# Position tiles of 128 in place of 112 in an agent-attention block on eight cores

## The chip, the cores and the metric

The kernel runs on the 8 cores of one Trainium2 chip. The batch of 32 images is split by image, so each core works on 4 images and no core talks to another. The metric is the device time of the slowest core, in microseconds. All arithmetic is in float32.

## The reference

`x` is (32, 256, 56, 56). Each image is normalised in 32 groups of channels, goes through an agent-attention block, and is added to its own input. With N = 3136 positions, 8 heads of 32 channels and 49 agents:

```python
q = group_norm(conv1x1(x, q_w)); k = group_norm(conv1x1(x, k_w)); v = group_norm(conv1x1(x, v_w))
at = q.reshape(B, C, 7, 8, 7, 8).mean(axis=(3, 5))                  # 49 agents: pooled q
agent_attn = softmax(einsum('bhad,bhnd->bhan', at * scale, kh) + pb1 + pb2)   # over the 3136 positions
agent_v = einsum('bhan,bhnd->bhad', agent_attn, vh)
q_attn = softmax(einsum('bhnd,bhad->bhna', qh * scale, at) + ab1 + ab2)       # over the 49 agents
xo = einsum('bhna,bhad->bhnd', q_attn, agent_v) + depthwise3x3(v)
out = x + group_norm(conv1x1(xo, p_w))
```

The four bias terms are large tables, (8, 49, 3136) for each of the two score matrices.

## The kernel before

**Layout and tiles.** Channels lie on the partitions, in 2 halves of 128. The 3136 positions of an image are cut in two ways. A chunk is 8 image rows, 448 positions, and there are 7. Where positions have to lie on the partitions (the stationary side of a matmul, or the result of a turn, which is a transpose on TensorE), a chunk is cut into SUBS = 4 tiles of SUB = 112 positions, 28 in an image.

**Programs.** Each engine has a program of its own, written by hand in a fixed order, and the engines meet in semaphores that count (`Count`). There is no planner. PE below is TensorE, DVE VectorE, ACT ScalarE, POOL GpSimd; SP issues nearly all transfers.

**An image, in the order of PE's program.**
1. The convolutions of q and k (`conv`, L1242), 4 matmuls a chunk each. PSUM banks are copied out by ACT (L666) and measured by DVE (L859).
2. `turn_v` (L1263): v turned tile by tile, 14 banks of 4 tiles; ACT copies a bank out (L685). The last four of these banks stand between the agent scores.
3. Group 0, then group 1, of 4 heads each. `agent_scores` (L1314, 448 columns), DVE adds the bias and takes the maximum (L1065); ACT takes the exponential (L716); `turn_weights` (L1324) turns the weights of a pair of heads and a chunk, 4 tiles into one bank; ACT (L726) and DVE (L1084) copy the bank out; `agent_sums` (L1338) multiplies by v. Among these stand the query scores of chunks 0 and 1.
4. The main loop, over chunks c = 0 to 6: `turn_query(c)` (L1387) turns the query weights of chunk c; `query_scores(c + 2)` (L1285); the depthwise convolution on PE (L1406), whose rows of v come by a transfer from DRAM; `attend(c)` (L1426); `project(c - 1)` and the next image's v (L1242).

The query weights of a chunk pass through every engine before PE can turn them: PE scores (L1285), DVE adds the bias (L992, two score banks, each of 2 tiles and 4 heads), DVE maxima (L1011), POOL subtracts them (`shift`, L603), ACT exponential (L731), DVE sums and reciprocal (L1111, L1112), POOL multiplies (`scale`, L609), PE turns (L1387), ACT copies into P2 (L815). POOL also adds nine shifted products of the depthwise convolution for chunks 2, 4 and 6 (L629), with products made by ACT (L791).

**Buffers.** T2 holds the query scores of two chunks. P2 holds the turned query weights in two slots of one chunk. The agent scores of a pair of heads and a chunk (a unit) have 16 slots of 448 in the tensor A, four of them in the second half of T2. The query bias is made once, stored in DRAM, and loaded for each chunk (L486) into `sb_bias`.

**Prologue.** The bias tables are made by matmuls (L1233, one for a tile) that ACT copies out (L659). After 24 of the 28 tiles ACT normalises half of the first x (L656), on which the first convolution waits.

## Time and profile before

| what | value |
|---|---|
| median of 2 runs | 884.48 us (883.29 to 885.68) |
| the profiled execution | 886.54 us |
| its span, slowest core (core 1) | 884.8 us |
| spans of the 8 cores | 873.9 to 884.8 us |
| PE busy | 791.0 us (89%) |
| DVE busy | 628.9 us (71%) |
| ACT busy | 470.5 us (53%) |
| POOL busy | 390.1 us (44%) |
| DMA | mean 163 GB/s |

The span runs from the first to the last instruction of the slowest core; the execution's own time is 1.74 us more. The clock that TensorE was granted is 0.975 of full speed on this core. The first image runs to about 315 us, the second to about 520, the third to about 723. A share of busy time is a mean over stages that are bound by different engines, so it is read by stage.

### The profile page before, as it was taken

The page shows a single profiled execution, that of the slowest core. Times are in us where ns is not written, and L with a number is a line of the kernel's source. Part 1 is how long each engine was busy: PE and PEld are TensorE (multiplying, and loading weights), DVE is VectorE, ACT ScalarE, POOL GpSimd, SP SyncE. Part 2 cuts the span into 40 slices and gives each one's busy share as a digit, 9 for nine tenths or more (in the row PEclk, how much of TensorE's full clock was granted, in tenths as well). Part 3 has the DMA queues.
Part 4 walks back from the last instruction along what each step waited for, and adds up shares of the span by engine and source line. Part 5 has one row for each costly group of instructions (what it writes and reads, how often), then busy time and mean ns, then how long its engine had stood idle before and what let it go on. Part 6 is the DMA issues. An engine that isn't in the chain of part 4 may idle for free.

```text
span 884.8 us, 16940 instructions; the slowest of 8 cores (873.9 to 884.8 us)
## 1 busy us (share of the span) xinstructions
PE 791.0 (89%) x6544; PEld 432.2 (49%) x6544; DVE 628.9 (71%) x1505; ACT 470.5 (53%) x873; POOL 390.1 (44%) x225
## 2 busy tenths in 40 slices
PE   7699888888999998888999999898899998898991
PEld 3355446544445455644545454654445544664540
DVE  5998677598439867679628877669726977757635
ACT  5433357456537246746735445666644535646654
POOL 0542201386914601266942620358761630148870
PEclk9799999899999999999999999999999999999995
DMA  8848654574605686485432598374632579357513
GB/s 257 294 159 301 207 185 133 133 173 106 178 1 169 186 259 188 124 190 127 106 103 84 186 248 269 116 185 102 157 105 76 174 205 284 123 144 172 127 33 145
DMA packets 64992, 144.14 MB, mean 163 GB/s; under 512 B 6080, under 2 KB 55488, under 8 KB 63760
## 3 DMA queue, kind: packets, MB, share of 16 engines
q1 hardware_dynamic: 64912, 143.05, 57.0%
q8 instruction: 53, 0.87, 0.4%
q14 instruction: 27, 0.22, 0.1%
HBM read 105.54 MB, written 37.49 MB: 162 GB/s over the span
## 4 chain that ended last, share of the span: by engine, by line
PE 57%; DVE 20%; ACT 9%; DMA 5%; POOL 4%; issue 4%; SPq 0%; ACTq 0%; DVEq 0%; POOLq 0%
PE conv L1242 32%; PE sum L1406 6%; DMA sb_bias<-query_bias_table 4%; PE turn L1324 4%; ACT sb_scores L716 4%; PE turn L1387 3%; POOL sb_scores L609 2%; PE score L1314 2%; DVE sb_scores L992 2%; DVE sb_query_sums L1111 2%; DVE sb_chunk_stats_of_x L859 2%; PE conv L1338 2%; PE sum L1314 2%; PE score L1285 2%; DVE sb_chunk_stats L859 1%
## 5 line engine op out<-in xcount | busy, mean ns | idle before, releaser
L1242 PE MATMUL conv<-sb_x_norm,sb_weights 128*128 128x448 f32 x672 | 260.1, 544 | 1.3 <-ACT sb_x_norm L656 1.3
L1242 PEld LDWEIGHTS conv<-sb_x_norm,sb_weights 128*128 128x128 f32 x672 | 127.0, 191 | 122.3 <-issue 119.2
L603 POOL TENSOR_TENSOR sb_scores<-sb_scores,sb_query_maxima 112x1568 f32<-112x1568 f32 x28 | 80.0, 2858 | 176.8 <-DVE sb_query_maxima L1004 152.6
L666 ACT COPY sb_k_then_projection<-conv 128x448 f32<-128x448 f32 x112 | 59.7, 533 | 152.3 <-PE conv L1242 152.3
L609 POOL TENSOR_TENSOR sb_scores<-sb_scores,sb_query_sums 112x1568 f32<-112x1568 f32 x28 | 80.0, 2858 | 98.3 <-DVE sb_query_sums L1112 55.4
L629 POOL TENSOR_TENSOR sb_v_by_position<-sb_v_by_position 128x440 f32<-128x440 f32 (+1 forms) x96 | 108.7, 1133 | 10.3
L1406 PE MATMUL sum<-sb_v_by_position,sb_depthwise_diagonals 128*32 128x440 f32 (+1 forms) x1056 | 105.6, 542 | 2.6 <-DMA sb_v_by_position<-v_rows 2.6
L859 DVE BATCH_NORM_STATS2 sb_chunk_stats<-sb_k_then_projection 128x6 f32<-128x448 f32 x112 | 64.9, 618 | 47.4 <-ACT sb_k_then_projection L666 47.3
L992 DVE TENSOR_TENSOR sb_scores<-score,sb_bias 112x392 f32<-112x392 f32 x112 | 57.2, 553 | 56.0 <-PE score L1285 23.3
L1242 PE MATMUL conv<-sb_scores,sb_weights 128*128 128x448 f32 x224 | 91.0, 550 | 0.0
L581 POOL TENSOR_TENSOR sb_k_then_projection<-sb_k_then_projection,sb_scores 128x896 f32<-128x896 f32 x21 | 43.7, 2088 | 95.6 <-ACT sb_k_then_projection L677 64.0
L1387 PE MATMUL turn<-sb_constants,sb_scores 112*113 112x112 f32 x448 | 59.3, 277 | 15.3 <-POOL sb_scores L609 7.7
L716 ACT ACTIVATE sb_scores<-sb_scores,sb_minus_agent_maxima 128x448 f32<-128x448 f32 (+1 forms) x80 | 64.8, 815 | 9.0 <-DVE sb_minus_agent_maxima L1074 9.0
L1324 PE MATMUL turn<-sb_constants,sb_scores 113*112 113x113 f32 x448 | 58.4, 269 | 10.9 <-ACT sb_scores L716 8.1
L1285 PE MATMUL score<-sb_agents_for_q,sb_q 64*112 64x98 f32 x896 | 59.1, 272 | 9.9 <-DVE sb_scores L992 7.5
L1285 PEld LDWEIGHTS score<-sb_agents_for_q,sb_q 64*112 64x112 f32 x896 | 49.7, 178 | 34.1 <-DVE sb_scores L992 16.4
L1387 PEld LDWEIGHTS turn<-sb_constants,sb_scores 112*113 112x113 f32 x448 | 51.2, 184 | 30.7 <-POOL sb_scores L609 14.2
L815 ACT COPY sb_scores<-turn 113x448 f32<-113x448 f32 x112 | 53.9, 531 | 21.9 <-PE turn L1387 21.9
L1242 PEld LDWEIGHTS conv<-sb_scores,sb_weights 128*128 128x128 f32 x224 | 40.6, 190 | 39.8 <-issue 38.6
L1406 PEld LDWEIGHTS sum<-sb_v_by_position,sb_depthwise_diagonals 128*32 128x32 f32 x1056 | 31.2, 110 | 58.3 <-issue 49.9
L731 ACT ACTIVATE sb_scores<-sb_scores 112x1568 f32<-112x1568 f32 x28 | 43.5, 1555 | 26.8 <-POOL sb_scores L603 26.5
L791 ACT ACTIVATE sb_v_by_position<-sb_v_padded,sb_params 128x440 f32<-128x440 f32 (+1 forms) x96 | 55.9, 663 | 0.0
(115 smaller groups left out, 1173.4 us busy)
## 6 DMA issues: line engine op xcount, KB each, us to landing
sb_v_by_position<-v_rows SPq DMA_DIRECT2D x132, 224.0 KB, 4.6
sb_bias<-query_bias_table SPq DMA_DIRECT2D x28, 686.0 KB, 7.0
sb_x_norm<-agent_bias_table SPq DMA_DIRECT2D x40, 448.0 KB, 6.9
sb_x_norm<-x SPq DMA_DIRECT2D x35, 448.0 KB, 5.2
v_rows<-sb_v_padded SPq DMA_DIRECT2D x32, 406.0 KB, 6.6
out<-sb_k_then_projection SPq DMA_DIRECT2D x28, 448.0 KB, 2.9
sb_scores<-x SPq DMA_DIRECT2D x21, 448.0 KB, 4.8
sb_bias<-agent_bias_table SPq DMA_DIRECT2D x16, 448.0 KB, 7.6
```

The source lines that it names most:

```text
L603: pool.tensor_tensor(t2, t2, QM[0:SUB, c % 2, :].unsqueeze(2).broadcast_to([SUB, SUBS * HEADS, AGENTS]), ALU.subtract).then_inc(q_sub.sem, 1)
L609: pool.tensor_tensor(t2, t2, QS[0:SUB, c % 2, :].unsqueeze(2).broadcast_to([SUB, SUBS * HEADS, AGENTS]), ALU.mult).then_inc(q_mul.sem, 1)
L629: pool.tensor_tensor(to, to, product, ALU.add).then_inc(dw_pool.sem, 1)
L666: act.copy(dst[:, t, c * CHUNK:(c + 1) * CHUNK], CV[(n + t) % 2][:, 0:CHUNK]).then_inc(cv_free.sem, 1)
L716: act.activation(scores, scores, ACT.Exp, bias=MINUS_MAX[:, h:h + 1], accum_out=UNIT_SUMS[:, h, p:p + 1]).then_inc(exp1.sem, 1)
L859: dve.bn_stats(stats, src).then_inc(s_stats, 1)
L992: dve.tensor_tensor(to, SC[g][0:SUB, 0:ALL_AGENTS].rearrange("p (s m a) -> p s m a", s=2, a=AGENTS), bias, ALU.add).then_inc(sc_free.sem, 1)
L1242: last = pe.matmul(CV[(n + t) % 2][:, 0:CHUNK], WT[:, j, k, t * P:(t + 1) * P], rhs(k), start=(k == 0), stop=(k == HALVES - 1))
L1285: last = pe.matmul(heads, Q[rows, t, n], agents, start=True, stop=True)
L1324: last = pe.transpose(TR[n % 2][0:SUB, 2 * SLOT * s:2 * SLOT * s + PAIR], unit_scores(k)[0:PAIR, SUB * s:SUB * (s + 1)], ident[0:PAIR, 0:P ...
L1387: last = pe.transpose(TR[n % 2][0:PAIR, SUB * s:SUB * (s + 1)], T2[0:SUB, c % 2, m:m + PAIR], ident[0:SUB, 0:SUB])
L1406: last = pe.matmul(out, DW[:, HALF_PATCHES * t + q, dx, :], rows, start=(dx == 1), stop=False, skip_group_check=True)
```

## The change

SUB becomes 128. An image has 25 tiles, the last of 64 positions. A chunk of 448 is three and a half tiles, so tiles cross from one chunk to the next, and two lists say which tiles belong to a chunk: `query_tiles(c)` gives 4, 3, 4, 3, 4, 3, 4 tiles, each chunk's tiles reaching at least to its end; `weight_tiles(c)` gives 3, 4, 3, 4, 3, 4, 4, none reaching past its chunk's end.

```diff
-SUB = 112
-SUBS = CHUNK // SUB
-TILES = N // SUB
+SUB = P
+SUBS = -(-CHUNK // SUB)
+TILES = -(-N // SUB)
+FIRST_OF_QUERIES = [(7 * c + 1) // 2 for c in range(CHUNKS)] + [TILES]
+FIRST_OF_WEIGHTS = [7 * c // 2 for c in range(CHUNKS)] + [TILES]
...
-        A = sb("scores", [P, 2 * QUERY_TABLE + 2 * PAIRS * CHUNK + 8 * CHUNK])
+        A = sb("scores", [P, 2 * QUERY_TABLE + 2 * PAIRS * CHUNK + 10 * CHUNK])
...
-        P2 = A[:, A_P2:A_Y].rearrange("p (s g n) -> p s g n", s=2, g=PAIRS)
+        P2 = A[:, A_P2:A_Y].rearrange("p (g n) -> p g n", g=PAIRS)
...
-                    t2 = heads_of(T2[0:SUB, c % 2, :])
+                    t2, m = weights_in(c)
...
-                    if c >= 2:
-
-                        act.wait_ge(y_full.sem, y_full.at(i, c - 1))
+                    if c:
+
+                        act.wait_ge(y_full.sem, y_full.at(i, c - c % 2))
...
-                        act.copy(P2[0:PAIR, c % 2, p, :], TR[n % 2][0:PAIR, 0:CHUNK]).then_inc(tr_free[n % 2].sem, 1)
+                        act.copy(P2[0:PAIR, p, at:at + width], TR[n % 2][0:PAIR, 0:width]).then_inc(tr_free[n % 2].sem, 1)
...
-                        for s in range(SUBS):
-                            last = pe.transpose(TR[n % 2][0:SUB, 2 * SLOT * s:2 * SLOT * s + PAIR],
-                                                unit_scores(k)[0:PAIR, SUB * s:SUB * (s + 1)], ident[0:PAIR, 0:PAIR])
+                        for s, u in enumerate(weight_tiles(c)):
+                            last = pe.transpose(TR[n % 2][0:rows_of(u), 2 * SLOT * s:2 * SLOT * s + PAIR],
+                                                weights_of_tile(g, c, e, u), ident[0:PAIR, 0:PAIR])
```

The same goes through every step that works on tiles: the maxima, the shift, the exponential, the sums and the scale work on 32 or 24 rows of 49 (`weights_in`), the second of a chunk's two score banks holds two tiles or one, and the query bias is loaded in 128 rows of 4 or 3 tiles. v is turned in 12 banks of 4 tiles and, for each half, one bank of the single 64-row tile. P2 becomes one ring of 896 positions, 7 tiles, for two chunks; the copy of an even chunk is 512 wide and reaches into what `attend(c - 1)` reads, so ACT waits for that `attend`. The agent scores get 18 slots; two chunks of the same heads lie next to each other, since a tile may cross between them. In the prologue ACT normalises x after 21 of 25 tiles.

PE's program in the main loop of the first image, before: from `attend(0)` to the first half of `turn_query(2)`. In a row stand line, operation, what is written and read, the shape written, and how many.

```order
L1426 MATMUL sum<-sb_scores,sb_agent_v 32x448 x8
L1285 MATMUL score<-sb_agents_for_q,sb_q 112x98 x8
L1387 MATMUL turn<-sb_constants,sb_scores 113x112 x8
L1285 MATMUL score<-sb_agents_for_q,sb_q 112x98 x8
L1387 MATMUL turn<-sb_constants,sb_scores 113x112 x8
...
L1426 MATMUL sum<-sb_scores,sb_agent_v 32x448 x8
L1285 MATMUL score<-sb_agents_for_q,sb_q 112x98 x8
L1242 MATMUL conv<-sb_scores,sb_weights 128x448 x4
L1387 MATMUL turn<-sb_constants,sb_scores 113x112 x8
```

The same piece after the change.

```order
L1470 MATMUL sum<-sb_scores,sb_agent_v 32x448 x8
L1327 MATMUL score<-sb_agents_for_q,sb_q 128x98 x8
L1431 MATMUL turn<-sb_constants,sb_scores 113x128 x6
L1327 MATMUL score<-sb_agents_for_q,sb_q 128x98 x8
L1431 MATMUL turn<-sb_constants,sb_scores 113x128 x6
...
L1470 MATMUL sum<-sb_scores,sb_agent_v 32x448 x8
L1327 MATMUL score<-sb_agents_for_q,sb_q 128x98 x4
L1284 MATMUL conv<-sb_scores,sb_weights 128x448 x4
L1431 MATMUL turn<-sb_constants,sb_scores 113x128 x8
```

No step has moved; chunk 1 is turned in twice 6 in place of twice 8 instructions, the second bank of chunk 3's scores takes 4 in place of 8, and chunk 2 has as many as before, each with 128 positions.

DVE's program at the same place, before: the end of group 1, then chunk 2's and chunk 3's scores.

```order
L1011 TENSOR_REDUCE sb_query_maxima<-sb_scores 112x32
L1084 COPY sb_scores<-turn 112x392
...
L992 TENSOR_TENSOR sb_scores<-score,sb_bias 112x2x4x49 x2
L1111 TENSOR_REDUCE sb_query_sums<-sb_scores 112x32
L1112 RECIPROCAL sb_query_sums<-sb_query_sums 112x32
L992 TENSOR_TENSOR sb_scores<-score,sb_bias 112x2x4x49 x2
L1011 TENSOR_REDUCE sb_query_maxima<-sb_scores 112x32
L1127 TENSOR_SCALAR sb_scores<-sum,sb_params 128x448
```

And after, from the maxima of chunk 1 to those of chunk 3.

```order
L1051 TENSOR_REDUCE sb_query_maxima<-sb_scores 128x24
L1125 COPY sb_scores<-turn 128x392
...
L1031 TENSOR_TENSOR sb_scores<-score,sb_bias 128x2x4x49 x2
L1153 TENSOR_REDUCE sb_query_sums<-sb_scores 128x32
L1154 RECIPROCAL sb_query_sums<-sb_query_sums 128x32
L1031 TENSOR_TENSOR sb_scores<-score,sb_bias 128x4x49 x2
L1051 TENSOR_REDUCE sb_query_maxima<-sb_scores 128x24
```

The order is the same; what belongs to chunks 1, 3 and 5 works on 24 rows of 49 in place of 32, and the second pair of additions of such a chunk on half the elements.

## Rows read from the trace of the kernel before

**Rows 1.** The page's busy times, and the chain that ended last, by engine.

```profile
PE 791.0 (89%) x6544; PEld 432.2 (49%) x6544; DVE 628.9 (71%) x1505; ACT 470.5 (53%) x873; POOL 390.1 (44%) x225
PE 57%; DVE 20%; ACT 9%; DMA 5%; POOL 4%; issue 4%; SPq 0%; ACTq 0%; DVEq 0%; POOLq 0%
```

**Rows 2.** Stretches of the second image: from:to, length, busy time of each engine, granted clock.

```profile
390.00:407.00 17.00, 14.97 (x122) 8.29 (x122) 16.76 (x26) 8.56 (x16) 13.80 (x8) 1.00 0.71 163
462.00:480.00 18.00, 18.00 (x51) 9.10 (x49) 13.18 (x42) 8.86 (x16) 4.17 (x2) 1.00 0.20 64
```

**Rows 3.** Weight loads (PEld) in time: start, length of the group, count.

```profile
378.56 0.86 PEld L1285 LDWEIGHTS score<-sb_agents_for_q,sb_q 64*112 64x112 f32 x16 [0.73 <-issue]
403.34 0.30 PEld L1212 LDWEIGHTS turn<-sb_channel_stats,sb_constants 128*128 128x128 f32 x2
403.56 0.30 PEld L1242 LDWEIGHTS conv<-sb_scores,sb_weights 128*128 128x128 f32 x2
```

**Rows 4.** All instructions of a line and shape: busy us, mean ns.

```profile
L603 POOL TENSOR_TENSOR sb_scores<-sb_scores,sb_query_maxima 112x1568 f32<-112x1568 f32 x28 | 80.0, 2858 | 176.8 <-DVE sb_query_maxima L1004 152.6 <-DVE sb_query_maxima L1011 24.2
L581 POOL TENSOR_TENSOR sb_k_then_projection<-sb_k_then_projection,sb_scores 128x896 f32<-128x896 f32 x21 | 43.7, 2088 | 95.6 <-ACT sb_k_then_projection L677 64.0 <-DVE sb_scale_and_shift L903 17.9 <-DMA sb_scores<-x 13.6
L1011 DVE TENSOR_REDUCE sb_query_maxima<-sb_scores 112x32 f32<-112x1568 f32 x24 | 42.8, 1784 | 0.7
L1004 DVE TENSOR_REDUCE sb_query_maxima<-sb_scores 112x8 f32<-112x392 f32 x16 | 8.9, 556 | 0.0
```

**Rows 5.** The end of group 0's scores: PE, DVE, ACT in time.

```profile
335.17 0.65 PE L1263 MATMUL turn<-sb_constants,sb_v_padded 128*112 128x128 f32 x4
335.39 0.17 DVE L1074 TENSOR_REDUCE sb_minus_agent_maxima<-sb_unit_maxima 128x2 f32<-128x14 f32 x1
335.85 0.59 ACT L685 COPY sb_v_by_position<-turn 112x512 f32<-112x512 f32 x1 [2.04 <-PE turn L1263]
336.33 0.67 ACT L716 ACTIVATE sb_scores<-sb_scores,sb_minus_agent_maxima 128x448 f32<-128x448 f32 x1
```

**Rows 6.** A chunk's turn in group 0, and the end of group 1.

```profile
342.00 0.96 PE L1324 MATMUL turn<-sb_constants,sb_scores 113*112 113x113 f32 x8
342.89 1.02 PE L1314 MATMUL sum<-sb_k_then_projection,sb_agents_for_k 64*128 64x448 f32 x4
343.84 0.56 PE L1338 MATMUL conv<-sb_scores,sb_v_by_position 112*32 112x49 f32 x32
366.72 1.78 DVE L1011 TENSOR_REDUCE sb_query_maxima<-sb_scores 112x32 f32<-112x1568 f32 x1
369.12 0.56 PE L1338 MATMUL conv<-sb_scores,sb_v_by_position 112*32 112x49 f32 x32 [1.03 <-DVE sb_scores L1084]
```

**Rows 7.** The main loop of the second image, where PE or DVE waits.

```profile
379.81 0.43 SPq L486 DMA_DIRECT2D sb_bias<-query_bias_table  x1
388.87 1.04 DVE L992 TENSOR_TENSOR sb_scores<-score,sb_bias 112x392 f32<-112x392 f32 x2 [2.10 <-DMA sb_bias<-query_bias_table]
394.98 1.05 PE L1387 MATMUL turn<-sb_constants,sb_scores 112*113 112x112 f32 x8 [0.78 <-POOL sb_scores L609]
402.38 1.03 PE L1285 MATMUL score<-sb_agents_for_q,sb_q 64*112 64x98 f32 x16 [1.09 <-DVE sb_scores L992]
408.36 1.04 PE L1387 MATMUL turn<-sb_constants,sb_scores 112*113 112x112 f32 x8 [1.52 <-DVE sb_group_stats L874]
408.34 1.82 DVE L876 TENSOR_TENSOR sb_squares<-sb_group_stats 128x2 f32<-128x2 f32 x1
418.05 1.03 PE L1285 MATMUL score<-sb_agents_for_q,sb_q 64*112 64x98 f32 x16 [1.20 <-DVE sb_scores L992]
423.06 1.04 PE L1387 MATMUL turn<-sb_constants,sb_scores 112*113 112x112 f32 x8 [0.78 <-POOL sb_scores L609]
```

**Rows 8.** The last image's loop: PE waits for POOL.

```profile
841.92 1.04 PE L1387 MATMUL turn<-sb_constants,sb_scores 112*113 112x112 f32 x8 [1.34 <-POOL sb_scores L609]
```

**Rows 9.** The prologue: ACT's last copy ahead of the normalisation of x.

```profile
36.54 0.49 ACT L659 COPY sb_bias<-turn 112x392 f32<-112x392 f32 x1 [0.17 <-PE turn L1233]
```

More of the change, by code:

```diff
@@ L70 @@
 UNITS = GROUPS * CHUNKS * IN_GROUP
-UNIT_SLOTS = 16
 UNIT_BANKS = 4
@@ L650, in _ @@
             for u in range(TILES):
-                c, s = u // SUBS, u % SUBS
+                c = [u in query_tiles(k) for k in range(CHUNKS)].index(True)
+                s = u - FIRST_OF_QUERIES[c]
                 if u == NORM_X_AFTER:
@@ L684, in v_turned @@
                     act.wait_ge(tr_full.sem, tr_full.at(i, n + 1))
-                    act.copy(VT[0:SUB, SUBS * u:SUBS * (u + 1), P * t:P * (t + 1)], TR[n % 2][0:SUB, :].rearrange(
-                        "p (u c) -> p u c", u=SUBS)).then_inc(tr_free[n % 2].sem, 1)
+                    tiles, rows = (SUBS, SUB) if SUBS * (u + 1) <= TILES else (1, rows_of(TILES - 1))
+                    act.copy(VT[0:rows, SUBS * u:SUBS * u + tiles, P * t:P * (t + 1)],
+                             TR[n % 2][0:rows, 0:tiles * P].rearrange("p (u c) -> p u c", u=tiles)).then_inc(tr_free[n % 2].sem, 1)
                 for c in range(CHUNKS):
@@ L1260, in turn_v @@
                     pe.wait_ge(*turn_free(i, n))
-                    for s in range(SUBS):
-                        v = V_IN[:, t, SUB * (SUBS * u + s):SUB * (SUBS * u + s + 1)]
-                        last = pe.transpose(TR[n % 2][0:SUB, s * P:(s + 1) * P], v, ident)
+                    for s in range(min(SUBS, TILES - SUBS * u)):
+                        of = SUBS * u + s
+                        last = pe.transpose(TR[n % 2][0:rows_of(of), s * P:(s + 1) * P], V_IN[:, t, tile(of)], ident)
                     last.then_inc(tr_full.sem, 1)
@@ L1276, in query_scores @@
                         pe.wait_ge(sc_free.sem, sc_free.at(i, u))
-                        for s in range(2):
-                            n = slice(SUB * (u + s), SUB * (u + s + 1))
+                        tiles = query_tiles(c)[2 * j:2 * j + 2]
+                        for s, of in enumerate(tiles):
                             for t in range(HALVES):
@@ L1282, in query_scores @@
                                     at = s * HALF_AGENTS + t * IN_GROUP * AGENTS
-                                    heads = SC[g][0:SUB, at:at + IN_GROUP * AGENTS]
+                                    heads = SC[g][0:rows_of(of), at:at + IN_GROUP * AGENTS]
                                     agents = M2[rows, t, IN_GROUP * AGENTS * g:IN_GROUP * AGENTS * (g + 1)]
-                                    last = pe.matmul(heads, Q[rows, t, n], agents, start=True, stop=True)
-                                    if s == 1 and t == HALVES - 1:
+                                    last = pe.matmul(heads, Q[rows, t, tile(of)], agents, start=True, stop=True)
+                                    if s == len(tiles) - 1 and t == HALVES - 1:
                                         last.then_inc(sc_full.sem, 1)
@@ L1331, in agent_sums @@
                         pe.wait_ge(*turn_read(i, TR_WEIGHTS + unit(g, c, e)))
-                    for s in range(SUBS):
+                    for s, u in enumerate(weight_tiles(c)):
+                        rows = slice(0, rows_of(u))
                         for e in range(IN_GROUP):
```

127 lines of the change are left out of this document (75 added, 52 removed).

## The prediction

> **What bounds the kernel now.** I read the page's busy times and its chain first [rows 1]. PE is busy for 89% of the span, but the chain that ended last lies on PE for only 57% of it, 20% is DVE, 9% ACT, 5% DMA and 4% POOL. So a saving on PE alone does not pass through, and the stages have to be told apart, which the stretches of the second image do [rows 2]. From 462 to 480 us, projections and the next image's convolutions, PE is busy for all 18 us; the change touches nothing there. From 390 to 407 DVE is busy for 16.76 of 17 us and PE for 14.97: the first half of the main loop waits for DVE, and for what DVE waits for. Then I read in time what ends PE's waits [rows 5 to 8]: ACT and DVE at the edges of the groups, a transfer and DVE and POOL in chunks 1 to 4 of the loop, POOL in the last image. The granted clock is 1.00 in both stretches of rows 2, that is 2.4 GHz.
>
> **What a tile costs on PE.** The number of instructions falls by 25/28, but each gets longer. Sixteen weight loads of 112 columns, two at a time on two halves of the rows, take 0.86 us, the last pair 0.18 of it, so the seven steps between pairs are about 0.098 us each [rows 3]; the matmuls behind them stream only 98 columns. Two weight loads of 128 columns begin 0.22 us before the next kind, 0.11 each, by their starts at 403.34 and 403.56 [rows 3]. I take the score matmuls as bound by their loads, so a pair goes from 0.098 to 0.098 x 128/112 = 0.112 us. A two-tile bank of scores (8 pairs) takes 0.11 us longer; a one-tile bank (4 pairs) takes 4 x 0.112 = 0.45 for 8 x 0.098 = 0.78, 0.34 less. A turn of agent weights streams 113 columns over 112 loaded; 8 take 0.89 us with the change of kind [rows 6], some 0.097 each, and I take 0.11 with 128 columns loaded: four tiles twice are 8 x 0.013 = +0.10, three tiles twice 6 x 0.11 - 8 x 0.097 = -0.12. A turn of query weights streams 128 columns in place of 112, again 0.11 for 0.099: a chunk of four tiles +0.18, of three 12 x 0.11 - 16 x 0.099 = -0.26. PE as a whole gains under 1 us an image by this, most of it in the turns of v.
>
> The Trainium skill says the same of loads ("TensorE: Matmul & The Clock Gate", LDWEIGHTS (loading the stationary operand)): their time goes with the columns, P / 1.2 ns, an estimate of 93 ns for 112 and 107 for 128. The trace agrees, with 0.098 and 0.11.
>
> **What it costs elsewhere.** DVE's maxima are 1784 ns for 1568 elements and 556 for 392 [rows 4], so 1.04 ns an element, and 1176 elements take 1.37 us: -0.41 for each maximum and each sum of chunks 1, 3, 5. The two one-tile additions of such a chunk save 196 elements each, -0.41 together at that rate. POOL's shift is 2858 ns for 1568 elements [rows 4]. No row shows it on 128 partitions; if it goes by elements alone, 3 tiles take 2.14 us, -0.71, and 4 tiles are unchanged. Chunks 0, 2, 4, 6 cost DVE, POOL and ACT what they cost before. I take this end, since other operations of POOL already run on 128 partitions; the other end is a rival below.
>
> **An image, from its convolutions on.** The scores of chunk 0 add 2 x 0.11 on PE, half of it ahead of a wait that DVE ends: +0.15.
>
> The last turn of v stands ahead of ACT's first exponential. PE starts it at 335.17, ACT copies it at 335.85 and goes on to the exponential at 336.33, though the maxima were there at 335.56 [rows 5]. With one tile for four, PE is done 0.33 us sooner and the copy is a quarter as wide: -0.6, up to the maxima.
>
> In group 0 the turn, the next scores and the sums over v follow each other on PE without a gap from 342.00 to 343.84 [rows 6]. Turns of 3 and 4 tiles alternate, -0.12 and +0.10, and the sums, 0.56 us with their drain, have a quarter fewer matmuls in three chunks, some -0.1 each: -0.2 for the group up to its last scores. At the end of group 1 PE waits 1.03 us for DVE, which was held by the maxima of chunk 1 from 366.72 [rows 6]; these are now 3 tiles: -0.4. So the main loop starts 1.2 us earlier.
>
> Main loop: the first turns and scores, all of four tiles, take back 0.3. Then the transfer of chunk 3's bias, issued at 379.81, lands 9 us later and releases DVE at 388.87 [rows 7]. It carries 0.60 MB for 0.70. At the 163 GB/s of this part of the loop (the last column) [rows 2] 0.10 MB are 0.6 us, and nothing if the landing waits for something else; I take the middle, -0.35. DVE from there to 402.38 is bound by its own work: the second additions of chunk 3 -0.41, its maxima -0.41. PE's wait of 1.09 us goes almost wholly, and the next, 1.52 us until 408.36 [rows 7], is still DVE's, with the sums of chunk 3 shorter by 0.41. The sum at 408.36 is 1.2 - 0.3 + 0.35 + 0.82 + 0.4 = 2.5 us earlier. The chain of small operations on DVE behind it and the sums and scale of chunk 4 (four tiles) are as long as before, so PE's turn at 423.06 is 2.5 earlier as well, and PE waits longer ahead of it. From there PE sets the pace: chunk 4 +0.18, scores of chunk 6 +0.1 (its last tile has 64 positions), chunk 5 -0.26, chunk 6 about 0. An image is 2.5 - 0.15 = 2.35 us shorter; three of them 7.0.
>
> The wait that the ring of P2 adds to ACT costs nothing: `attend(c - 1)` stands ahead of `turn_query(c)` in PE's own program, and for even c ACT has waited for it already to copy its result out. Behind it stand the copies of chunk c and its products for POOL; without that cover an `attend` of 1 us would be added four times an image.
>
> The last image has no x to normalise and no next v, and POOL ends PE's wait of 1.34 us ahead of the turn of chunk 5 [rows 8]. It reaches the loop's middle 1.25 us earlier, as above. The shift and the scale of chunk 3 give 1.4 ahead of its turn: 2.65. PE from there: chunk 3 and the one-tile scores of chunk 5 -0.45, chunk 4 and the scores of 6 +0.4, and the wait of 1.34 at 841.92 goes, since POOL has saved 1.4 more and DVE 0.6: 4.0 by then, 4.2 with chunk 5's turn. Less 0.15: 4.1.
>
> Prologue: ACT's copies go by 0.66 us (0.49, and 0.17 idle ahead of it [rows 9]); with 7 tiles for 8 in the third window the first x is normalised one copy earlier, -0.7.
>
> **Sum.** 7.0 + 4.1 + 0.7 = 11.8 us from the profiled execution's own 886.54 us, that is 874.7, or 0.9867 of it. That execution is 0.2% above the median of the runs shown, so the median becomes 884.48 - 11.8 = **872.6 us**, -1.3%.
>
> **Rivals.**
> *PE gains in full.* If a load of 128 columns hides behind a matmul, the agent turns stay at 0.097 and the scores at 0.098. Then each four-tile term above loses its +0.1: 0.9 to 1.1 us more an image, 4 us in all, 868.6. For it speaks that the loads of rows 3 overlap matmuls; against it, that 98 streamed columns do not need 0.098 us.
>
> *The waits collapse.* The waits of the loop [rows 7] that end on DVE or POOL are 0.78 + 1.09 + 1.52 + 1.20 + 0.78 = 5.4 us, and I count 1.3 of them as gained. If they go altogether, because a shorter operation of POOL also lets DVE's small ones through sooner (L876 takes 1.82 us while POOL works [rows 7]), an image gives up to 6.4 us, 20 in three, and the time is near 860. Against it, the four-tile chunks keep their full length. The Trainium skill has it ("SBUF — State Buffer", Who interferes with whom) that a DVE instruction with two SBUF inputs and a POOL instruction exclude each other for the whole instruction; the 1.82 us of L876 agrees.
>
> *POOL pays for partitions.* At 128/112 a four-tile operation takes 3.27 us (+0.41) and a three-tile one 2.45 (-0.41). The scales of chunks 2 and 4 are in the path: +0.8 an image, 3 in the last: 878.
>
> *POOL pays more, and the time goes up.* L581, on 128 partitions, takes 2088 ns for 896 elements [rows 4], 2.33 ns an element for 1.82. At that rate four tiles are 3.65 us (+0.8), three 2.74 (-0.1). In the loop of an image the scales of 2 and 4 and the shift of 4 lie in the path, +1.6 to 2.4, and DVE's chain behind L876 waits for a longer operation several times, up to +2: an image loses 1.3 on balance, and the last gains only 1. That is 884.48 + 3.9 - 1 - 0.7 = 886.7. It decides from a four-tile shift of about 3.4 us on. Against it: L581 reads two full inputs, the shift one and a broadcast.
>
> **How the numbers follow.** My forecast 0.52 (own range 868 to 878), PE gains in full 0.16, waits collapse 0.10, POOL by partitions 0.14, POOL more 0.08. The range of 862 to 884 leaves out the further half of the collapse and most of the last case. A measurement of this kernel tells about 2% from no change, here 866.8 and 902.2: faster 0.17, most of it the collapse and a part of the first rival; slower 0.02; within 0.81.
>
> **What would show it.** The page after: shift and scale of 24 rows near 2.15 us and of 32 near 2.86; sixteen loads of 128 columns for scores in about 0.96 us in place of 0.86; the exponential right behind the maxima of group 0; PE's wait for DVE ahead of chunk 4's second scores gone, the one ahead of the turn of chunk 3 still there; image length 202.7 for 205 us. Wrong would be the sum if POOL's time on 128 partitions grows, or if PE's waits before 423 change by more than 1.5 us an image.

## The result, and the profile after

The changed kernel takes 876.37 us (median of 11 runs), the kernel before in the same comparison 889.0 us (10 runs); the ratio is 0.9853, with a 95% interval of 0.9817 to 0.9889. In a later comparison it was 0.9873 (0.9846 to 0.9901). The prediction was 0.9867, same by the bound of 2%, and both intervals hold it. In some runs of either kernel the cores of one die were granted a lower clock and took longer; the ratios leave these runs out, the two medians of the first sentence do not. The profiled execution took 871.51 us, its cores 862.4 to 869.7 us.

Single cores of one kernel differ by up to 11 us, so I read positions as means: the start of an instruction in each image, from the image's first agent scores on (L1314 before, L1356 after), over the 8 cores of the profiled run and the three images that have a next one (24 values), and over 8 for the last image. A length is the distance between two images' first agent scores.

| mean over the cores, us | before | after | difference |
|---|---|---|---|
| start to the first agent scores | 115.28 | 115.23 | -0.05 |
| an image that has a next one (24) | 205.03 | 202.80 | -2.23 |
| the last image, to the end | 147.49 | 142.75 | -4.74 |
| mean span of 8 cores | 877.85 | 866.38 | -11.5 |

A second profile of the changed kernel shows how far such means scatter. There the first agent scores start at 115.92, an image takes 203.68, the last one 142.87, and the mean span is 869.81, that is 8.0 us less than before. Up to `attend(6)` the two profiles differ by 0.15 us; the rest of the 0.88 lies behind it. The shortest image of the 24 took 202.38 us before and 200.42 after, 1.96 less.

The page after, busy times and the chain, beside [rows 1]:

```profile
PE 783.3 (90%) x6130; PEld 426.5 (49%) x6130; DVE 611.1 (70%) x1505; ACT 460.0 (53%) x870; POOL 374.6 (43%) x225
PE 61%; DVE 26%; ACT 7%; issue 3%; POOL 1%; DMA 1%; ACTq 0%; DVEq 0%
```

The chain has lost most of its DMA (5% before) and POOL (4%), and has gained PE and DVE. It is one core of one execution. The stretch that answers to the first of [rows 2], on core 0 (from:to, length, busy time of PE, weight loads, DVE, ACT, POOL, granted clock, DMA share, GB/s):

```profile
381.65:398.65 17.00, 15.78 (x132) 9.46 (x130) 16.76 (x27) 9.85 (x17) 15.82 (x10) 1.00 0.55 142
```

DVE is as full as before, 16.76 of 17 us, and PE has come from 14.97 to 15.78: the loop's first half is still DVE's.

What one operation costs now, by line and shape (busy us, mean ns):

```profile
L636 POOL TENSOR_TENSOR sb_scores<-sb_scores,sb_query_maxima 128x1568 f32<-128x1568 f32 x16 | 45.7, 2859 | 172.1 <-DVE sb_query_maxima L1043 150.7 <-DVE sb_query_maxima L1051 21.4
L636 POOL TENSOR_TENSOR sb_scores<-sb_scores,sb_query_maxima 128x1176 f32<-128x1176 f32 x12 | 26.3, 2189 | 6.5 <-DVE sb_query_maxima L1051 6.5
L1051 DVE TENSOR_REDUCE sb_query_maxima<-sb_scores 128x24 f32<-128x1176 f32 x12 | 16.5, 1374 | 0.3
L1031 DVE TENSOR_TENSOR sb_scores<-score,sb_bias 128x196 f32<-128x196 f32 x24 | 6.9, 331 | 2.6 <-PE score L1327 2.6
```

POOL's shift of 1568 elements takes 2859 ns on 128 partitions, 2858 on 112 [rows 4]. Here it pays for elements and not for partitions. Both rivals in which it pays for partitions are out.

Weight loads on PE, start, length of the group, count, beside [rows 3]; first the turn of agent weights in the kernel before, then two groups of the changed one:

```profile
341.97 0.77 PEld L1324 LDWEIGHTS turn<-sb_constants,sb_scores 113*112 113x112 f32 x8
```

```profile
342.42 0.75 PEld L1366 LDWEIGHTS turn<-sb_constants,sb_scores 113*128 113x128 f32 x8
369.44 0.97 PEld L1327 LDWEIGHTS score<-sb_agents_for_q,sb_q 64*128 64x128 f32 x16 [0.73 <-issue]
```

Sixteen score loads went from 0.86 to 0.97 us; 0.96 was worked out. Eight loads for the turn of agent weights did not get longer.

The start of the first exponential, beside [rows 5]; DVE's maxima are there at 327.88, PE's one-tile turn was copied by ACT in 0.26 us, and the exponential follows at 327.98:

```profile
327.48 0.30 PE L1305 MATMUL turn<-sb_constants,sb_v_padded 128*64 128x128 f32 x1
327.71 0.17 DVE L1114 TENSOR_REDUCE sb_minus_agent_maxima<-sb_unit_maxima 128x2 f32<-128x14 f32 x1
327.82 0.26 ACT L720 COPY sb_v_by_position<-turn 64x128 f32<-64x128 f32 x1 [1.68 <-PE turn L1305]
327.98 0.67 ACT L751 ACTIVATE sb_scores<-sb_scores,sb_minus_agent_maxima 128x448 f32<-128x448 f32 x1
```

The main loop of the second image in time, PE and DVE where they wait or waited, beside [rows 7]:

```profile
377.67 1.02 DVE L1031 TENSOR_TENSOR sb_scores<-score,sb_bias 128x392 f32<-128x392 f32 x2
390.48 1.14 PE L1327 MATMUL score<-sb_agents_for_q,sb_q 64*128 64x98 f32 x16 [0.19 <-DVE sb_scores L1031]
395.99 1.72 DVE L914 TENSOR_TENSOR sb_squares<-sb_group_stats 128x2 f32<-128x2 f32 x1
396.01 0.91 PE L1431 MATMUL turn<-sb_constants,sb_scores 128*113 128x128 f32 x6 [0.96 <-DVE sb_group_stats L912]
405.59 0.69 PE L1327 MATMUL score<-sb_agents_for_q,sb_q 64*128 64x98 f32 x8 [1.26 <-DVE sb_scores L1031]
410.61 1.13 PE L1431 MATMUL turn<-sb_constants,sb_scores 128*113 128x128 f32 x8 [1.12 <-POOL sb_scores L642]
```

DVE's wait for chunk 3's bias is gone. PE's wait ahead of chunk 4's second scores fell from 1.09 to 0.19, the one ahead of chunk 3's turn from 1.52 to 0.96. The two behind it grew a little: as means over the 24 images from 1.05 to 1.26 ahead of chunk 5's second scores, and from 0.77 to 1.08 in the turn of chunk 4, of which 0.98 is for POOL. In the last image PE no longer waits for POOL: the turn of chunk 5, which waited 1.34 us [rows 8], starts without a wait.

```profile
823.62 3.27 PE L1284 MATMUL conv<-sb_scores,sb_weights 128*128 128x448 f32 x8
826.73 0.82 PE L1431 MATMUL turn<-sb_constants,sb_scores 128*113 128x128 f32 x6
```

**Where the time came from.** Mean positions, after minus before, from the image's first agent scores:

| start of | three images | last image |
|---|---|---|
| first exponential | -0.66 | -0.66 |
| `attend(0)` | -1.29 | -1.17 |
| turn of chunk 3 | -3.00 | -2.98 |
| turn of chunk 4 | -3.05 | -3.58 |
| turn of chunk 5 | -2.63 | -4.84 |
| turn of chunk 6 | -2.83 | -5.34 |
| `attend(6)` | -2.13 | -4.65 |

From the turn of chunk 6 to `attend(6)`, 0.7 us is lost in every image, and this I had not seen coming. Chunk 6's last tile has 64 positions. Its turns in the changed kernel:

```profile
437.98 3.04 PE L1431 MATMUL turn<-sb_constants,sb_scores 128*113 128x128 f32 x16
440.95 2.44 PE L1450 MATMUL sum<-sb_v_by_position,sb_depthwise_diagonals 128*32 128x448 f32 x24
```

These 16 turns take 2.97 us up to the next kind; before, 16 turns with 0.37 us of waiting in them took 2.27. By the starts of single instructions (438.095, 438.202, 438.405, 438.642) two turns of 128 rows are 0.109 us apart, the step into the one of 64 rows takes 0.20 and the step out of it 0.24.

**The clock.** Two stretches come at two speeds. From the loop's first turn to `attend(0)` a core needs 7.41 us before, but in 9 of the 32 images 8.95 or 10.6 us; after, 7.69 in all 32 but one, 7.92. From:to and the granted clock (eighth), core 1 before and core 0 after, first image:

```profile
162.00:166.00 4.00, 4.00 (x30) 3.02 (x32) 0.85 (x2) 2.97 (x5) 0.00 (x0) 0.50 0.18 45
```

```profile
162.00:166.00 4.00, 4.00 (x46) 1.69 (x48) 2.63 (x4) 3.56 (x7) 0.60 (x1) 1.00 0.07 18
```

That is 1.2 GHz against 2.4. But after, the lower clock comes some 16 us sooner instead, at the end of group 0, in 15 of 32 images (4 before, 19 in the second profile of the changed kernel): here core 1 of the changed kernel, with its wait of 1.48 us for ACT ahead.

```profile
142.70 0.69 PE L1381 MATMUL conv<-sb_scores,sb_v_by_position 128*32 128x49 f32 x32 [1.48 <-ACT sb_scores L762]
144.41 1.74 PE L1366 MATMUL turn<-sb_constants,sb_scores 113*128 113x113 f32 x8 [0.28 <-ACT sb_scores L762]
```

```profile
146.00:148.00 2.00, 2.00 (x17) 1.79 (x16) 0.57 (x1) 2.00 (x4) 0.00 (x0) 0.50 0.18 70
```

Counted as mean less fastest, the positions ahead of the loop lose 0.21 us an image before and 0.98 after, the loop's start 0.66 and 0.02. The sums, 0.87 and 1.00, are alike: the lower clock has moved, and its total is not where the gain came from.

### The profile page after: what moved, and what is told of

It reads as the page before. It is cut to its first block, busy times and chain, and to the rows that moved or that the text cites. A ratio compares the mean times of both kernels' runs of the same rounds, so it can differ in the third digit from the quotient of the medians.

```text
span 869.7 us, 16109 instructions; the slowest of 8 cores (862.4 to 869.7 us)
## 1 busy us (share of the span) xinstructions
PE 783.3 (90%) x6130; PEld 426.5 (49%) x6130; DVE 611.1 (70%) x1505; ACT 460.0 (53%) x870; POOL 374.6 (43%) x225
## 4 chain that ended last, share of the span: by engine, by line
PE 61%; DVE 26%; ACT 7%; issue 3%; POOL 1%; DMA 1%; ACTq 0%; DVEq 0%
PE conv L1284 31%; PE sum L1450 7%; PE turn L1366 4%; PE score L1327 4%; PE turn L1431 4%; DVE sb_chunk_stats_of_x L897 3%; ACT sb_scores L751 3%; PE score L1356 2%; PE conv L1381 2%; PE sum L1470 2%; DVE sb_query_maxima L1051 2%; DVE sb_scores L1031 2%; PE sum L1356 2%; DVE sb_query_sums L1153 2%; DVE sb_scores L1105 1%
## 5 line engine op out<-in xcount | busy, mean ns | idle before, releaser
L636 POOL TENSOR_TENSOR sb_scores<-sb_scores,sb_query_maxima 128x1568 f32<-128x1568 f32 (+1 forms) x28 | 72.0, 2572 | 178.6 <-DVE sb_query_maxima L1043 150.7
L642 POOL TENSOR_TENSOR sb_scores<-sb_scores,sb_query_sums 128x1568 f32<-128x1568 f32 (+1 forms) x28 | 72.0, 2573 | 96.0 <-DVE sb_query_sums L1154 49.9
L1031 DVE TENSOR_TENSOR sb_scores<-score,sb_bias 128x392 f32<-128x392 f32 (+1 forms) x112 | 52.2, 509 | 57.0 <-PE score L1327 31.3
L1327 PE MATMUL score<-sb_agents_for_q,sb_q 64*128 64x98 f32 (+1 forms) x800 | 60.7, 289 | 7.6 <-DVE sb_scores L1031 5.5
L1431 PE MATMUL turn<-sb_constants,sb_scores 128*113 128x128 f32 (+1 forms) x400 | 59.9, 285 | 8.3 <-POOL sb_scores L642 3.4
L1327 PEld LDWEIGHTS score<-sb_agents_for_q,sb_q 64*128 64x128 f32 (+1 forms) x800 | 50.7, 191 | 32.6 <-issue 18.2
L1366 PE MATMUL turn<-sb_constants,sb_scores 113*128 113x113 f32 (+1 forms) x400 | 56.3, 281 | 11.2 <-ACT sb_scores L751 8.3
L853 ACT COPY sb_scores<-turn 113x512 f32<-113x512 f32 (+2 forms) x112 | 54.5, 532 | 14.3 <-PE turn L1431 14.0
L1431 PEld LDWEIGHTS turn<-sb_constants,sb_scores 128*113 128x113 f32 (+1 forms) x400 | 49.1, 177 | 25.1 <-POOL sb_scores L642 8.3
L700 ACT COPY sb_v_padded<-conv 128x448 f32<-128x448 f32 x56 | 29.7, 530 | 47.2 <-PE conv L1284 47.2
```

Of the source, the lines that this page charges most:

```text
L636: pool.tensor_tensor(t2, t2, QM[:, c % 2, 0:m].unsqueeze(2).broadcast_to([P, m, AGENTS]), ALU.subtract).then_inc(q_sub.sem, 1)
L642: pool.tensor_tensor(t2, t2, QS[:, c % 2, 0:m].unsqueeze(2).broadcast_to([P, m, AGENTS]), ALU.mult).then_inc(q_mul.sem, 1)
L700: act.copy(dst[:, t, c * CHUNK:(c + 1) * CHUNK], CV[(n + t) % 2][:, 0:CHUNK]).then_inc(cv_free.sem, 1)
L1031: dve.tensor_tensor(to, SC[g][:, 0:n * HALF_AGENTS].rearrange("p (s m a) -> p s m a", s=n, a=AGENTS), bias, ALU.add).then_inc(sc_free.sem, 1)
L1327: last = pe.matmul(heads, Q[rows, t, tile(of)], agents, start=True, stop=True)
L1366: last = pe.transpose(TR[n % 2][0:rows_of(u), 2 * SLOT * s:2 * SLOT * s + PAIR], weights_of_tile(g, c, e, u), ident[0:PAIR, 0:PAIR])
```

## The experiments

### The last tile's turns over 128 rows

```diff
                         for s, u in enumerate(query_tiles(c)):
-                            rows = rows_of(u)
-                            last = pe.transpose(TR[n % 2][0:PAIR, SUB * s:SUB * s + rows],
-                                                T2[0:rows, c % 2, m:m + PAIR], ident[0:rows, 0:rows])
+                            last = pe.transpose(TR[n % 2][0:PAIR, SUB * s:SUB * (s + 1)],
+                                                T2[:, c % 2, m:m + PAIR], ident)
```

> The changed kernel with one edit: the query turn of the last tile (64 positions) runs over all 128 rows, so no turn of chunk 6 has another row count than its neighbours. Theory (changing between 128 and 64 rows stalls the array): in the changed kernel the four groups of chunk 6 are each about 0.75 us apart for four turns, with steps of 0.20 us into and 0.24 us out of the 64-row turn where equal ones step by 0.109. All steps become 0.109, chunk 6's turn falls from 2.97 us to about 2.4, -0.55 an image, -2.2 us of the whole, ratio to the changed kernel 0.9975. Rival (ACT's copies of 448 columns, one for each group, set the pace): the turn stays at 2.9 to 3.0 us and the time does not move.

Measured: ratio to before 0.9835 (0.9809 to 0.9862), which overlaps the changed kernel's interval, so the time alone does not tell. The trace does (core 0, the same place):

```profile
439.42 1.04 PE L1430 MATMUL turn<-sb_constants,sb_scores 128*113 128x128 f32 x8
440.79 1.10 PE L1430 MATMUL turn<-sb_constants,sb_scores 128*113 128x128 f32 x8 [0.33 <-ACT sb_scores L853]
441.82 2.44 PE L1449 MATMUL sum<-sb_v_by_position,sb_depthwise_diagonals 128*32 128x448 f32 x24
```

2.40 us in place of 2.97, in all 32 images alike. ACT's copies of 448 columns are unchanged, so the rival falls: the change of row count is the cost. By the steps above a tile of 64 rows costs 0.22 us more than one of 128; 0.14 of it is won in each of the four turns of chunk 6, since PE now waits 0.33 us for ACT among them.

### POOL's operations of three-tile chunks at four tiles' width

```diff
                 def shift(c):
-                    t2, m = weights_in(c)
+                    t2, m = heads_of(T2[:, c % 2, :]), SUBS * HEADS
```

The same in `scale`; `QM` and `QS` are set to zero once at the start.

> The changed kernel with GpSimd's shift and scale of chunks 1, 3 and 5 run over 32 heads in place of 24 (the last 8 are of no use to anyone), everything else as changed. It takes POOL's part of the gain back: each of the six operations an image goes from 2.19 to 2.86 us. Theory of the prediction: POOL's part is 1.4 us in the last image's shift and scale of chunk 3 and 1.4 again in chunk 5, so the last image grows by about 2.5 (2.0 to 2.8), and the other images by at most 0.3, since DVE ends the wait ahead of chunk 3's turn: +2.5 to 3.5 us in all, ratio to the changed kernel 1.003 to 1.004. Rival (DVE's small operations are held by POOL for as long as POOL works, so POOL counts in every image): +1 us an image on top, 6 us in all, 1.007. Rival (POOL is never on the path): nothing.

Measured: ratio to before 0.9913 (0.9893 to 0.9932), against 0.9853 and 0.9873. Mean image 204.13 for 202.80 us, of which 0.98 is there at `attend(6)`; the last image 144.54 for 142.75. I expected at most 0.3 an image and 2.0 to 2.8 for the last; both missed. The last image gives back 1.2 us at the turn of chunk 3 and another 0.5 at chunk 5's. The other images were the surprise, and the rival on DVE's small operations is the one that holds for most of it. DVE and POOL in this run, core 3:

```profile
394.30 2.86 POOL L642 TENSOR_TENSOR sb_scores<-sb_scores,sb_query_sums 128x1568 f32<-128x1568 f32 x1
397.11 2.86 POOL L636 TENSOR_TENSOR sb_scores<-sb_scores,sb_query_maxima 128x1568 f32<-128x1568 f32 x1
397.28 2.71 DVE L917 TENSOR_TENSOR sb_group_variance<-sb_group_stats,sb_squares 128x2 f32<-128x2 f32 x1
399.94 3.72 POOL L662 TENSOR_TENSOR sb_v_by_position<-sb_v_by_position 128x440 f32<-128x440 f32 x3
```

A DVE operation on two elements lasts 2.71 us and ends at 399.99, with POOL's shift (399.97). In the changed kernel L914 takes 1.72 us and ends at 397.71, with the shift that began at 394.84 and took 2.85. With POOL's scale longer the shift starts behind it without a gap, the four slow small operations sum to 5.8 us in this image in place of 4.8, and PE waits longer ahead of chunk 5's second scores (1.63 for 1.26 as a mean). Only 7 of the 24 images are like this one; as a mean the slow ones sum to 5.22 us for 4.81. Followed through DVE's program, 0.40 of the 0.98 us arises in this chain and 0.20 at a pair of two-element operations 8 us ahead of it (0.16 and 0.86 us for 0.66 and 0.16). Another 0.2 lies between the turns of chunks 4 and 5, where 9 of 24 images have the lower clock for 3 in the changed kernel. The rest, 0.18, is of the size of the scatter between two profiles of one kernel, 0.15.

The Trainium skill has this ("SBUF — State Buffer", Who interferes with whom): a DVE instruction with two SBUF inputs contends with a POOL instruction that reads SBUF, and their shared ports are an exclusive lock. The trace agrees, 2.71 us to the end of POOL's instruction.

### DVE's maxima and sums of three-tile chunks at four tiles' width

```diff
-                    t2, m = weights_in(c)
+                    t2, m = heads_of(T2[:, c % 2, :]), SUBS * HEADS
                     dve.tensor_reduce(QM[:, c % 2, 0:m], t2, AX.X, ALU.max).then_inc(
```

The same in `query_sums`.

> The changed kernel with DVE's maxima and sums of chunks 1, 3 and 5 run over 32 heads in place of 24 (the last 8 are of no use), everything else as changed: six operations an image go from 1.37 to 1.78 us. Theory of the prediction: +0.4 at the maxima of chunk 1, +0.4 at the maxima of chunk 3, +0.4 at its sums, all three on the path of an image that has a next one: turn of chunk 3 later by 1.2, image +1.2; last image +0.3 to 0.8, where POOL or PE leads. In all +4.2 us (3.9 to 4.6), ratio 1.005. Rival (PE leads after the change and DVE has slack): under 1 us in all.

Measured: ratio to before 0.9927 (0.9904 to 0.9951); mean image 204.88 for 202.80, the last 143.34 for 142.75. Among the fastest images, that is at full clock, the loop's first turn is 0.41 later, the turn of chunk 3 0.88 and `attend(6)` 0.89: two of the three steps of 0.4, the third is hidden. It is the maxima of chunk 3: DVE comes 0.41 later to a two-element operation that POOL holds in both kernels, and is held there for 0.26 us in place of 0.66. The last image is 0.40 later at `attend(6)` at full clock, as worked out. What the mean has beyond this is clock: 9 of 32 images have the lower clock at the loop's start again, where the changed kernel has none. The next run takes this alone.

### Only the maxima of chunk 1 longer

```diff
-                    t2, m = weights_in(c)
+                    t2, m = (heads_of(T2[:, 1, :]), SUBS * HEADS) if c == 1 else weights_in(c)
```

> The changed kernel with one operation an image longer: DVE's maxima of chunk 1 over 32 heads in place of 24, 0.41 us. Theory (two effects: DVE ends PE's wait at the end of group 1, so the loop starts 0.4 later; and the longer idle of PE there brings the lower clock back that the kernel before had at the loop's start, in 9 of 32 images, and the changed one in none of 32): the loop starts 0.4 later, 7 to 12 of 32 images take 1.5 to 3.2 us longer for the first turns and depthwise sums, an image grows by 1.0 as a mean, the whole by 3.5 to 4.5, ratio to the changed kernel 1.005. Rival (the clock has nothing to do with this wait): +0.4 an image, 1.6 in all, 1.002, and no image with the lower clock at the loop's start.

Measured: ratio to before 0.9918 (0.9883 to 0.9953), an interval that overlaps both of the changed kernel, so the time alone does not tell. At full clock the loop starts 0.41 us later. In 7 of 32 images its first stretch takes 9.25 or 10.87 us for 7.69. Mean image 204.32 for 202.80 in one profile of the changed kernel and 203.68 in the other. PE's wait for DVE at the end of group 1 is what was lengthened, 0.70 in the changed kernel, here 1.10; core 2, first image:

```profile
157.02 0.69 PE L1381 MATMUL conv<-sb_scores,sb_v_by_position 128*32 128x49 f32 x32 [1.10 <-DVE sb_scores L1125]
```

```profile
160.00:164.00 4.00, 4.00 (x28) 3.51 (x32) 0.10 (x1) 2.33 (x4) 0.00 (x0) 0.50 0.07 18
```

All three kernels with this wait at 1.03 to 1.1 us (before, and both with the longer maxima) show the lower clock there, in 9, 9 and 7 of 32 images, and so does the next one (12); the seven runs with 0.7 us show it in none of 224 (none is more than 0.4 us over the fastest). Two edits that lengthen DVE's work ahead of this wait, one of them by a single operation, bring the lower clock back there, so this wait does bring it on. The times of the run do not resolve what that costs.

### The kernel before with a shorter bias transfer

```diff
-                    sp.dma_start(query_slots(c), b2_dram[c]).then_inc(b2_loaded[c % 2].sem, 16)
+                    m = slice(0, 3 * ALL_AGENTS if c in (3, 5) else SUBS * ALL_AGENTS)
+                    sp.dma_start(query_slots(c)[:, m], b2_dram[c][:, m]).then_inc(b2_loaded[c % 2].sem, 16)
```

> The kernel before with one edit: the transfer of the query bias of chunks 3 and 5 brings three of its four tiles (the last tile's bias is left out, and stale values are added there). Theory (bytes): DVE's wait ahead of chunk 3's first addition, 0.57 us as a mean over the cores and images before, falls to about 0.1, and an image gets 0.4 shorter, 1.2 us in three, ratio to the kernel before 0.9985. Rival (the transfer waits for others in its queue, so its own size counts for nothing): the wait stays at 0.5 to 0.6 and in the changed kernel it went because DVE comes there later or the transfer is issued sooner against it.

Measured: ratio 0.9975 (0.9945 to 1.0006); the time alone does not exclude no change. In the trace DVE's mean wait ahead of chunk 3's first addition goes from 0.57 to 0.00 in the images that have a next one, DVE starts there 0.53 sooner, and PE's turn of chunk 3 0.37 sooner; it is still 0.34 at `attend(6)`, where two profiles of one kernel differ by 0.15. The mean image is 0.6 shorter. Bytes count. In the last image, where DVE comes to this addition sooner, it waits for the transfer for 3.77 us before, 2.69 here and 2.77 in the changed kernel.

### DVE's small operations later

```diff
                     add_query_bias(c, (0,))
                     add_query_bias(c, (1,))
                     query_sums(c - 1)
+                    if prefetch and c == 5:
+                        group_variance()
+                        scale_and_shift(GN_X)
...
                     if prefetch and c == 2:
-                        group_means(i, 1 + GN_X, GROUP_SUMS_X)
-                        scale_and_shift(GN_X)
+                        group_means(i, 1 + GN_X, GROUP_SUMS_X, False)
```

`group_means` now only copies the sums out; ACT's `norm_x(0)` and `norm_x(1)` stand one place later. The changed kernel ran beside it:

> The changed kernel once more, as the measure for the two runs beside it on the same chip. Ratio to the kernel before 0.985 again (0.982 to 0.989); mean length of its first three images 202.8 us, last image 142.8.

It gave 0.9873 (0.9846 to 0.9901), mean image 203.68, 0.9 more than expected, last 142.87.

> The changed kernel with DVE's seventeen small operations for the next x's statistics (variance, reciprocal root, scale and shift) moved from ahead of chunk 5's first additions to behind its second one and the sums of chunk 4, and ACT's two normalisations of x one place later each. Theory (in the changed kernel this chain of 7.7 us holds the additions of chunk 5 and the sums and scale of chunk 4, and through them PE, by 1.26 us ahead of the second scores and 0.98 ahead of the turn of chunk 4): both waits go, the turn of chunk 4 starts 2.0 us sooner (1.5 to 2.2), three images give 6 us, ratio to the changed kernel 0.993. Rival (the convolution of the next v in chunk 4 then waits for the normalisation of x, which comes 5 to 6 us later than before): PE waits there for what it has won, no change, or longer by up to 2 us an image.

Measured: ratio to before 0.9804 (0.9777 to 0.9832), an interval below that of the changed kernel; 869.33 us against 875.15 on the same chip, 0.993. PE, core 0:

```profile
408.39 0.69 PE L1334 MATMUL score<-sb_agents_for_q,sb_q 64*128 64x98 f32 x8
409.01 3.27 PE L1291 MATMUL conv<-sb_scores,sb_weights 128*128 128x448 f32 x8
412.12 1.04 PE L1438 MATMUL turn<-sb_constants,sb_scores 128*113 128x128 f32 x8
413.09 1.14 PE L1334 MATMUL score<-sb_agents_for_q,sb_q 64*128 64x98 f32 x16
415.07 1.10 PE L1438 MATMUL turn<-sb_constants,sb_scores 128*113 128x128 f32 x8 [0.84 <-ACT sb_scores L853]
```

Both waits are gone, and the turn of chunk 4 starts 2.35 us sooner; 1.5 to 2.2 was expected. ACT, whose copy out of the first turns now comes behind a normalisation, takes 0.84 back; 1.59 stays to `attend(6)`. Next v does not wait. So in the changed kernel the bound of this stretch was this chain, as the prediction had it for 408 to 423 us of the kernel before [rows 7], and it could be moved. (The chain has eighteen operations, not seventeen.)

In its new place the chain lies under one POOL instruction, and from its first to its last operation takes 5.89 us for 7.56. POOL, then DVE, core 0:

```profile
406.24 2.86 POOL L642 TENSOR_TENSOR sb_scores<-sb_scores,sb_query_sums 128x1568 f32<-128x1568 f32 x1 [0.77 <-DVE sb_query_sums L1159]
406.42 2.71 DVE L924 TENSOR_SCALAR sb_group_variance<-sb_group_variance 128x2 f32<-128x2 f32 x1
```

The operation held here, for 2.71 us to 409.13, has one input, not two: POOL's instruction, which ends at 409.10, holds this kind too. How much of the 1.59 us comes from the shorter chain and how much from its place in DVE's order was not told apart.

### Both edits together

The chain later, and the turn over 128 rows.

> The changed kernel with both edits: the chain of small operations later, and the last tile's query turn over 128 rows. If both count by themselves: -2.0 an image in three and -0.57 in four, -8.3 us of the changed kernel, near 868 - 6 = 862 to 864 us, ratio to the kernel before 0.976. Rival (the later chain's gain is given back at the next v): only the 2.3 us of the rows, 0.983.

Measured: 867.24 us, ratio 0.9780 (0.9749 to 0.9810), mean image 200.59, last 142.13, cores 856.6 to 862.2 us. 862 to 864 us and 0.976 were expected. Its ratio is the lowest of all, but the intervals of the later chain alone and of the next run overlap it. In the trace the two gains add: at `attend(6)` it is 2.21 and 2.36 us ahead of the two profiles of the changed kernel, 1.6 + 0.6.

### The first query scores into PE's wait

```diff
+                query_scores(1, (0,))
                 agent_sums(0, CHUNKS - 1)
                 turn_weights(1, 0)
                 turn_weights(1, 1)
-                query_scores(1, (0,))
```

This is on top of both edits.

> The kernel with both edits (chain later, last turn over 128 rows) and a third: PE computes the first query scores of chunk 1 ahead of the last sums of group 0, where it waits 1.48 us for ACT, in place of behind the first turns of group 1. Theory: the scores take 1.07 us and fit into the wait, so all behind them starts up to 1.07 us sooner, but ACT's exponentials of group 1 and DVE's maxima of chunk 1 were late there too, so 0.5 to 1.0 an image, 2 to 4 us in all; and with PE busier the lower clock ahead of the loop (in 18 of 32 images, some 1.1 us each) gets rarer, up to 2 us more. 0.995 of the kernel with both edits (0.993 to 0.998). Rival (ACT and DVE set group 1's pace): the wait only moves, the loop starts within 0.2 us of where it did, no change.

Measured: ratio 0.9794 (0.9758 to 0.9829), not to be told from 0.9780. The wait at the end of group 0 fell from 1.48 to 0.41 us and came back 4.6 us later as one of 1.05, core 0:

```profile
346.05 0.69 PE L1388 MATMUL conv<-sb_scores,sb_v_by_position 128*32 128x49 f32 x32 [0.41 <-ACT sb_scores L762]
350.65 0.51 PE L1373 MATMUL turn<-sb_constants,sb_scores 113*128 113x113 f32 x3 [1.05 <-ACT sb_scores L751]
```

At full clock the loop starts at 42.60 us for 42.59: the rival, ACT's exponentials set group 1's pace. The lower clock did not go either; it moved with the wait. With both edits it begins in 18 of 32 images, 27.9 to 30.0 us after the first agent scores; here in 17 of 32, at 31.9 to 34.2. In both it begins within 2.5 us behind the end of the wait of over 1 us. Core 0, first image, from 152 to 154 us, the clock in the eighth place:

```profile
152.00:154.00 2.00, 2.00 (x39) 1.60 (x38) 1.22 (x6) 1.65 (x5) 2.00 (x1) 0.50 0.00 0
```

## Why the prediction was right, and where its steps were off

The mechanism and the sum hold. The terms do not all hold. In an image that has a next one, what was won ahead of the loop beyond the sum and what chunk 6 took back nearly cancel, and the last image won more than was worked out. That the number came so close is in part luck: in the second profile of the changed kernel the same sum gives 8.0 us. (884.48 less 11.8 is 872.7, not 872.6.)

- **Start of the exponential.** -0.6 was worked out, and -0.66 is measured from the first agent scores. The +0.15 for the scores of chunk 0 lies ahead of these.
- **The agent-weight turn: mis-sized.** I took 0.11 us for a turn with 128 columns loaded. It stayed at 0.097, as the rival "PE gains in full" had it for this one operation; scores (0.112 for 0.099 from pair to pair on core 0) and query turns (0.109 for 0.099) grew as worked out. At full clock group 0's part, up to its following query scores, gives 0.64 in place of 0.2, and the loop starts 1.68 us earlier from the first agent scores, not 1.2.
- **The Trainium skill's rule** that a load takes P / 1.2 ns ("TensorE: Matmul & The Clock Gate", LDWEIGHTS (loading the stationary operand)), an estimate of 107 ns for 128 columns, is near the scores, 0.112, and does not fit the agent turns, whose steps are 0.097 with 128 loaded and 113 streamed columns. There the measurement decides.
- **The bias transfer.** -0.35 an image, taken as a middle between two ends, and 0.34 measured by itself, with a scatter of 0.15.
- **Chunk 3 on DVE, up to its turn.** 2.5 was worked out; 3.00 is the mean, and 2.67 the difference of the earliest starts. The lower clock at the loop's start, 0.65 of the mean, is gone, but what it costs ahead of the loop has grown by 0.77. PE's wait at chunk 4's second scores went almost wholly, and the next stayed DVE's, as predicted. One of DVE's two late steps of 0.4 that I counted, the maxima of chunk 3, is hidden (the run with longer maxima and sums gives 0.88 for all three): DVE comes sooner to a small operation that POOL holds, and is held the longer. I had put the time up to DVE's own work alone.
- **POOL in the images that have a next one: missed.** I had its shorter operations on the path in the last image alone. Taken away in the changed kernel, they cost 0.98 us in each of the others, 0.6 of it in DVE's small operations. The rival "the waits collapse" had the mechanism, POOL holding DVE's small operations, but not its size: from the kernel before to the changed one the four slow members of the chain of [rows 7] went from 4.91 to 4.81 us only, and the waits of 1.20 and 0.78 us behind it stayed.
- **Chunk 6: missed.** "About 0" was +0.70. I had read its instruction count, not its shapes: the tile of 64 positions changes the row count of the turns eight times.
- **P2 as one ring.** In the windows read ACT's copies wait for PE's turns alone; no wait for `attend` shows, as predicted. It was not tried by itself, nor were the two more score slots.
- **Last image.** 4.2 worked out from its first agent scores on, 4.74 measured (4.62 in the second profile): the turn of chunk 3 -2.98 for 2.65, and the turn of chunk 5 -4.84 for 4.0; chunk 6 takes 0.7 of it back.
- **Prologue.** 0.7 worked out. On the cores that keep the full clock the first convolution starts 0.70 us sooner, counted from the first group sums, and 0.47 of it reaches the first agent scores. On those that have the lower clock in part of the 25 us before these scores, the way there is 0.24 us longer than before (88.69 for 88.45). They are five cores in place of three, and so the mean is -0.05. In all nine profiles with tiles of 128 they are the cores whose first convolution starts within 11.3 us of the group sums (41 of 72); on the other 31 it takes 11.9 us and more. On the 41, and on no other, PE waits 0.07 to 0.70 us for DVE 27 us after that start. Why this goes with the lower clock 50 us later stays open.

Sum: 3 x 2.23 + 4.74 + 0.05 = 11.5 us for 11.8, on the mean of the cores of the first profile.

## What to carry to other kernels

Cost an edit of tile sizes by the shapes that come out, the odd last one too: a remainder tile with another row count costs PE a step in and out each time it stands among others, and here running it over the full rows took that away and added nothing; the extra rows have to hold finite values. A long POOL instruction can hold DVE operations of two elements, here with two inputs and with one, so a saving on POOL can be worth something even where no wait names POOL, and a saving on DVE can vanish there. A chain of tiny DVE operations is best put off the path, and, as argued and not tried by itself, where a single POOL instruction can catch it. Compare positions as means over cores and images, count images with a lower clock apart, and profile one kernel twice to see how far the means scatter: an image of this one was 202.80 us in one profile and 203.68 in the other.

## What the runs showed of the hardware

- A turn of 64 rows between turns of 128 costs 0.20 us to enter and 0.24 to leave, for 0.109 between equals. The last sums over v of an agent group, 24 instructions of 128 rows and 8 of 64, take 0.69 us where 32 of 128 take 0.56:

```profile
343.34 0.56 PE L1381 MATMUL conv<-sb_scores,sb_v_by_position 128*32 128x49 f32 x32
345.38 0.69 PE L1381 MATMUL conv<-sb_scores,sb_v_by_position 128*32 128x49 f32 x32 [1.48 <-ACT sb_scores L762]
```

- DVE operations on two elements last up to 2.71 us while POOL works, for 0.16 otherwise, and end with POOL's instruction; in the run with the later chain it is one with a single input.
- POOL's operations with one broadcast input cost 1.82 to 1.86 ns an element a partition, the same on 112 and 128 partitions.
- A wait of PE of 1.03 to 1.1 us ahead of the loop, in place of 0.7, brings half clock for the first turns in about a quarter of the images (37 of 128), some 1.5 or 3.2 us each time; the shorter wait in none of 224. At the end of group 0 PE waits 1.39 us in the kernel before, and the lower clock follows in 4 of 32 images; in the changed kernel it waits 1.48, and it follows in 15 of 32. Where work filled most of that wait, the wait came back later and the lower clock with it. Why it follows so much oftener in the changed kernel stays open.
